# Sums stages: each edge tile gathered once into a ring of 32 tiles, node rows spilled to DRAM meanwhile

### What is the reference?

```
def _L1_gnn_ref(h, ..., src, dst):
    z = h @ W1                       # per head
    e = leaky(a . [z[src], z[dst]])
    alpha = segment_softmax(e, dst)
    h = elu(segment_sum(alpha * z[src], dst))   # 4 heads; then the same with W2, 1 head
...
xn = _layernorm(x)
x = x + _L1_gnn_ref(xn, src, dst, ...) + _L1_mix_ref(xn[None], ...)[0]
```

### Which lines change?

The 196 distinct tiles are gathered once each, in 98 gather batches (392 indirect DMAs per stage, 440 before), into a ring of 32 tiles. A visit finds its tile in the ring by a register: visit number minus window, modulo 32. Since the two visits of a slot can use any two tiles of the ring, the multiplication becomes two instructions of 512 elements a partition with offsets worked out in registers, and five slots' windows, not four, are loaded at the loop's head. A slot still waits for the gather batch of its own number, as long as there is one. The gather indices of the distinct tiles are made in `prepare` (a load, a conversion, four transposes, a copy, a store) and loaded over `k.src` at the end of the first odds stage. The ring takes room in SBUF that the MixingKeys buffers had: those are placed in `k.x`, whose 3.3 MB are stored to DRAM at the end of the first odds stage and loaded back in the first sums stage, after the last MixingKeys matmul (slot 105 of 110); the stage ends only when they are back.

```
+RING = 32
+NGR = ET // BP
 # prepare
+                sp.dma_start(linear[:, :], k.src_pad[0:ET, :].rearrange("(r t) e -> r (t e)", t=BP)).then_inc(linear_in, 16)
...
+                sp.wait_ge(tile_src_ready, 2)
+                sp.dma_start(k.tile_src_dram, tile_src[:, :]).then_inc(tile_src_out, 16)
...
+                sp.wait_ge(tile_src_out, 16)
...
+def tile_gather(pool, k, t, s, table, rows_free):
...
+    def run(half, turn, count, more):
+        u = turn % 2
+        pool.wait_ge(s.index_ready, half + 1)
+        for n in range(count):
+
+            after(pool, rows_free, half * DEEP + n - DEEP + 1)
+            if n == DEEP - 1 and more:
+                index_load(half + 1, 1 - u)
+            pool.sem_inc(s.fence, 1)
+            for m in range(BATCH):
+                at = n * BATCH + m
+                pool.indirect_dma_start(t.rows[:, turn * DEEP * BATCH + at, :], None, table,
+                                        bass.IndirectOffsetOnAxis(ap=t.index[:, u, at:at + 1], axis=0)).then_inc(s.rows_in[n], 16)
...
 # MixingKeys
+        spare = self.k.x.rearrange("p t c -> p (t c)")
...
+        self.centred = piece(0, 4, h=HK)
+        self.square = piece(4, 4, h=HK)
...
+        sp.wait_ge(self.whole_psum, 1)
+        sp.dma_start(self.k.x.rearrange("p t c -> p (t c)"), self.k.x_dram).then_inc(self.x_in, 16)
+        sp.wait_ge(self.x_in, 16)
 # edge_odds, SyncE, after its loop
+                if first:
+                    sp.dma_start(k.src[:, 0:NGR * BATCH], k.tile_src_dram[:, 0:NGR * BATCH]).then_inc(tile_src_in, 16)
+                    sp.dma_start(k.x_dram, k.x.rearrange("p t c -> p (t c)")).then_inc(x_out, 16)
+                    sp.wait_ge(tile_src_in, 16)
+                    sp.wait_ge(x_out, 16)
 # edge_sums
-        t.rows = sb("rows", [P, DEEP, BATCH, C])
+        t.rows = sb("rows", [P, RING * SUB, C])
...
-                edge_gather(pool, k, t, s, table, s.weighted_ready)
+                tile_gather(pool, k, t, s, table, s.weighted_ready)
...
                 def slot(b, u, i, windows):
-                    dv.wait_ge(s.rows_in[u], (i + 1) * 16 * BATCH)
+                    if not isinstance(b, int) or b < NGR:
+                        dv.wait_ge(s.rows_in[u], (i + 1) * 16 * BATCH)
                     after(dv, s.summed, b - 1)
-                    dv.tensor_tensor(t.weighted[:, u % 2, :, 0:C].rearrange("p m (h d) -> p m h d", h=H),
-                                     t.rows[:, u, :, :].rearrange("p m (h d) -> p m h d", h=H),
-                                     spread(k.odds[:, bass.ds(b * BATCH, BATCH), 0:H], 3, C // H), ALU.mult).then_inc(s.weighted_ready, 1)
+                    for m in range(BP):
+                        tile = (BP * b + m - windows[BP + m]) & (RING - 1)
+                        ins = dv.tensor_tensor(t.weighted[:, u % 2, m * SUB:(m + 1) * SUB, 0:C].rearrange("p m (h d) -> p m h d", h=H),
+                                               t.rows[:, bass.ds(tile * SUB, SUB), :].rearrange("p m (h d) -> p m h d", h=H),
+                                               spread(k.odds[:, bass.ds(b * BATCH + m * SUB, SUB), 0:H], 3, C // H), ALU.mult)
+                    ins.then_inc(s.weighted_ready, 1)
                     if real(b, 1):
                         edge_add(dv, b - 1, u + 3, windows, k, t, s, W)
                     mix.vector(dv, i, u)
-                edge_loop(dv, slot, k, -1, until=NT)
+                edge_loop(dv, slot, k, -1, until=NT - 1, both=1)
```

More of the change, by code:

```diff
@@ L156, in prepare @@
         low = sb("low", [PB, BLK, EW], I32)
+        linear = sb("linear", [NGR, BATCH * P], I32)
+        linear_f = sb("linear_f", [NGR, BATCH * P])
+        tile_src = sb("tile_src", [P, -(-NGR // DEEP) * DEEP * BATCH], I32)
         wide = sb("wide", [NT, NP], I32)
@@ L160, in prepare @@
         pT = ps("pT", [P, 2, 512])
+        pL = ps("pL", [P, BATCH, NGR])
+        linear_in, linear_ready, linear_turned = sem("linear_in"), sem("linear_ready"), sem("linear_turned")
+        tile_src_ready, tile_src_out = sem("tile_src_ready"), sem("tile_src_out")
         tails_set, padded, edges_in, x_in = sem("tails_set"), sem("padded"), sem("edges_in"), sem("x_in")
@@ L268, in _ @@
                 dv.tensor_copy(k.rows[:, :, 0, :], low[:, :, :]).then_inc(rows_kept, 1)
+                dv.memset(tile_src[:, NGR * BATCH:], 0).then_inc(tile_src_ready, 1)
+                dv.wait_ge(linear_in, 16)
+                dv.tensor_copy(linear_f[:, :], linear[:, :]).then_inc(linear_ready, 1)
                 dv.wait_ge(wide_in, 16)
@@ L277, in _ @@
                         dv.tensor_copy(pairs, pT[:, n, b * EW:(b + 1) * EW].rearrange("p (s i) -> p s i", s=SUB)[:, :, 0:PB]).then_inc(dve, 1)
+                dv.wait_ge(linear_turned, BATCH)
+                dv.tensor_copy(tile_src.rearrange("p (r c) -> p c r", c=BATCH)[:, :, 0:NGR], pL[:, :, :]).then_inc(tile_src_ready, 1)
             @block.tensor
@@ L290, in _ @@
                                          k.ident[0:PB, 0:PB]).then_inc(turned, 1)
+                pe.wait_ge(linear_ready, 1)
+                for m in range(BATCH):
+                    pe.transpose(pL[:, m, :], linear_f[:, m * P:(m + 1) * P], k.ident[0:NGR, 0:NGR]).then_inc(linear_turned, 1)
 def normalise(dv, g, source, s, t):
@@ L513, in edge_gather, with index_load, steps @@
         pool.wait_ge(s.rows_in[u], 16 * BATCH * len(range(u, NBR, DEEP)))
+def tile_gather(pool, k, t, s, table, rows_free):
+    assert ET % BP == 0 and RING - (NT - 1) >= BP * DEEP and RING % (BP * DEEP) == 0
+    HALVES, TURNS = -(-NGR // DEEP), RING // (BP * DEEP)
+    def index_load(half, u):
+        pool.sem_inc(s.fence, 1)
+        pool.tensor_copy(t.index[:, u, :], k.src[:, bass.ds(half * DEEP * BATCH, DEEP * BATCH)]).then_inc(s.index_ready, 1)
+    def run(half, turn, count, more):
[5 more added lines that the diff above has]
+                index_load(half + 1, 1 - u)
+            pool.sem_inc(s.fence, 1)
+            for m in range(BATCH):
+                at = n * BATCH + m
+                pool.indirect_dma_start(t.rows[:, turn * DEEP * BATCH + at, :], None, table,
+                                        bass.IndirectOffsetOnAxis(ap=t.index[:, u, at:at + 1], axis=0)).then_inc(s.rows_in[n], 16)
+    def steps(i):
+        for turn in range(TURNS):
+            run(TURNS * i + turn, turn, DEEP, True)
+    index_load(0, 0)
+    loop(pool, (HALVES - 1) // TURNS, steps)
+    for half in range((HALVES - 1) // TURNS * TURNS, HALVES):
+        run(half, half % TURNS, min(DEEP, NGR - half * DEEP), half + 1 < HALVES)
+    for u in range(DEEP):
+        pool.wait_ge(s.rows_in[u], 16 * BATCH * len(range(u, NGR, DEEP)))
 def edge_near(ac, b, u, k, t, s):
@@ L580, in edge_add, with edge_loop @@
         dv.tensor_tensor(into, into, t.p_sum[:, c:c + 1, 0:width], ALU.add).then_inc(s.added, 1)
-def edge_loop(eng, slot, k=None, ahead=0, until=NBR // DEEP):
+def edge_loop(eng, slot, k=None, ahead=0, until=NBR // DEEP, both=0):
     def steps(i):
@@ L587, in steps @@
         missing = -first if isinstance(first, int) and first < 0 else 0
-        windows = [None] * BP * missing + (list(windows_of(eng, k, first + missing, DEEP - missing)) if k else [None] * BP * DEEP)
+        windows = [None] * BP * missing + (list(windows_of(eng, k, first + missing, DEEP + both - missing)) if k else [None] * BP * DEEP)
         for u in range(DEEP if not isinstance(i, int) else min(DEEP, NBR - i * DEEP)):
-            slot(i * DEEP + u, u, i, windows[u * BP:(u + 1) * BP])
+            slot(i * DEEP + u, u, i, windows[u * BP:(u + 1 + both) * BP])
     loop(eng, until, steps)
@@ L1586, in place, with piece @@
         self.w = sb("mix_w", [P, KC, W])
-        self.xT = sb("mix_xT", [P, KC, P])
-        self.small = [sb(f"mix_{name}", [P, HK]) for name in ("total", "mean", "var", "vareps", "root", "rstd", "factor")]
[L1589 to L1595, removed]
+        spare = self.k.x.rearrange("p t c -> p (t c)")
+        def piece(at, count, **split):
+            at, count = at * 256, count * 256
+            (name, size), = split.items()
+            return spare[:, at:at + count].rearrange(f"p ({name} n) -> p {name} n", **split)
+        self.xT = piece(24, 1, c=KC)
+        self.small = [sb(f"mix_{name}", [P, HK]) for name in ("total", "mean", "var", "vareps", "root", "rstd", "factor")]
+        self.centred = piece(0, 4, h=HK)
+        self.square = piece(4, 4, h=HK)
+        self.kv = spare[:, 8 * 256:12 * 256]
+        self.zeros = spare[:, 12 * 256:14 * 256]
+        self.sums = piece(14, 2, c=PAIRS)
+        self.wq, self.wo = piece(16, 4, c=PAIRS), piece(20, 4, c=PAIRS)
+        self.inner = piece(4, 4, c=PAIRS)
+        self.x_in = sem("mix_x_in")
         self.banks = ps("mix_banks", [P, W])
@@ L1831, in edge_odds @@
         SPLITS = 10
+        tile_src_in, x_out = sem("tile_src_in"), sem("x_out")
         with nc.Block() as block:
@@ L2716, in program @@
```

(2 more changed lines are left out.)

### What does the profiler show before the change?

How to read it: one execution, slowest core, us unless ns; L and a number is a source line. 1 busy time by engine, 2 the same in 40 slices (tenths; PEclk the granted TensorE clock), 3 DMA queues, 4 the chain that set the end, 5 groups by cost and what they waited for, 6 DMA issues and landing times. The chain is left out here.

```text
span 4539.9 us, 64822 instructions
## 1 busy us (share of the span) xinstructions
PE 3259.1 (72%) x17445; PEld 2344.1 (52%) x17446; DVE 2304.4 (51%) x3995; ACT 1544.8 (34%) x3523; POOL 1604.7 (35%) x1581
## 2 busy tenths in 40 slices
PE   5888787669978879999868566666545666641993
PEld 2466666338856657777657344444343444431662
DVE  3588888875542212222359765555574444351333
ACT  1344444105532212222249444444103444420330
POOL 1177777000001100000000377777006777724004
PEclk9999999889989989999965688888656676755996
DMA  3366666110020000000025233333262333352113
GB/s 117 127 190 193 189 193 192 55 38 13 6 79 1 0 1 1 0 0 0 5 84 176 91 94 93 91 90 93 70 223 84 100 100 100 101 172 90 55 59 105
DMA packets 194938, 393.76 MB, mean 87 GB/s; under 512 B 35481, under 2 KB 96136, under 8 KB 194824
## 3 DMA queue, kind: packets, MB, share of 16 engines
q0 software_dynamic: 82432, 244.34, 18.7%
q1 hardware_dynamic: 112424, 148.40, 10.0%
HBM read 344.22 MB, written 48.79 MB: 87 GB/s over the span
## 5 line engine op out<-in xcount | busy, mean ns | idle before, releaser
L502 POOL DMA_INDIRECT sums_rows<-z_table,sums_index x880 | 923.4, 1049 | 261.5 <-issue 251.0
L568 PE MATMUL sums_p_sum<-sums_weighted,sums_hot 128*128 128x260 f32 (+1 forms) x1760 | 584.7, 491 | 440.7 <-DVE sums_weighted L2136 382.3
L568 PEld LDWEIGHTS sums_p_sum<-sums_weighted,sums_hot 128*128 128x128 f32 x1760 | 416.9, 246 | 596.7 <-issue 506.9
L502 POOL DMA_INDIRECT attend_first_rows<-kv_table,attend_first_index x440 | 452.1, 1028 | 130.8 <-issue 125.5
L2136 DVE TENSOR_TENSOR sums_weighted<-sums_rows,second_odds 128x1024 f32<-128x1024 f32 x220 | 270.2, 1228 | 410.1 <-DMA sums_rows<-z_table,sums_index 210.1
L557 PE MATMUL attend_first_p_look<-first_node,attend_first_hotT 128*128 x888 | 227.1, 400 | 125.4 <-DVE attend_first_product L667 124.8
L521 ACT ACTIVATE sums_distance<-kept_lane,edges_rel 128x128 f32<-128x128 f32 x888 | 283.3, 389 | 3.1 <-PEq L124 1.7
L1375 ACT ACTIVATE experts_act<-experts_pW,experts_offset,experts_scale 128x640 f32<-128x640 f32 x160 | 141.4, 884 | 409.3 <-PE experts_pW L1422 409.3
L1337 DVE SCALAR_TENSOR_TENSOR experts_y<-experts_pS,experts_gate,experts_y 128x256 f32<-128x256 f32 x200 | 96.8, 484 | 348.0 <-PE experts_pS L1446 348.0
L557 PEld LDWEIGHTS attend_first_p_look<-first_node,attend_first_hotT 128*128 128x128 f32 x888 | 163.9, 194 | 188.1 <-issue 169.1
L2023 PE MATMUL odds_banks<-odds_es_parts,odds_hots 128*128 128x100 bf16 (+1 forms) x2688 | 183.6, 231 | 96.2 <-DVE odds_hots L1871 60.5
(11 more groups left out here) (413 smaller groups left out, 6037.7 us busy)
## 6 DMA issues: line engine op xcount, KB each, us to landing
odds_cast<-rows_dram SPq DMA_DIRECT2D x224, 256.0 KB
sums_rows<-z_table,sums_index POOLq DMA_INDIRECT x880
mix_qkv<-project_first_outs SPq DMA_DIRECT2D x25, 384.0 KB, 2.5
slots<-route_zeros SPq DMA_DIRECT2D x60, 128.0 KB
slot_experts_rows<-slots SPq DMA_DIRECT2D x60, 128.0 KB
results<-slot_experts_y SPq DMA_DIRECT2D x58, 128.0 KB
attend_first_rows<-kv_table,attend_first_index POOLq DMA_INDIRECT x440, 3.7
kv_table<-project_first_outs SPq DMA_DIRECT2D x25, 256.0 KB, 2.0
```

The lines of the kernel that those rows point to most:

```text
L502: pool.indirect_dma_start(t.rows[:, n, m, :], None, table, bass.IndirectOffsetOnAxis(ap=t.index[:, u, at:at + 1], axis=0)).then_inc(s.rows ...
L568: ins = pe.matmul(t.p_sum[:, u % 2 * BP + m, 0:width], t.hot[:, u % DEEP, c, :], t.weighted[:, u % 2, c, 0:width], start=n == 0, stop=n == ...
```

### How long did it take before?

| | |
|---|---|
| time, median of 3 runs (lowest to highest) | 4554.81 us (4551.16 to 4564.52) |
| the profiled execution's own time, its span | 4541.79 us, 4539.9 us |
| busy: PE, DVE, ACT, POOL | 72%, 51%, 34%, 35% |
| L502 POOL, gathers of both sums stages | 880, busy 923.4 us, idle before them 261.5 us (issue 251.0) |
| L2136 DVE, multiplication, 128x1024 | 220, 1228 ns each |
| L580 DVE, addition into the sums, 128x260 | 440, 422 ns each |
| L568 PE, one-hot matmul | 1760, 491 ns each |

### What did the forecast say?

Gathers on GpSimd were taken to bound the second sums stage, the VectorE and TensorE round the first. Terms -18 - 6 + 25 + 3 + 3 = +7 us gave 4562 us, range 4528 to 4600.

### Faster or slower?

The kernel needs nearly the same time, 0.28% more.

The changed kernel takes 4565.3 us (median of 16 runs, 4560.0 to 4579.6) against 4554.7 us before (16 runs, 4543.9 to 4564.5): 1.0028 times the time before, 95% interval 1.0019 to 1.0038. It is slower, by just under 0.3%. Its profiled execution has a span of 4558.1 us against 4539.9 us.

What follows compares the result with a forecast made beforehand.

Steps and rivals of the forecast that it cites:

- the register work: First sums stage, loop's head: registers for two more windows and eight ring offsets, partly hidden, estimated 0.6 us more a round.
- the reload of the node rows: Loading the node rows back near the first sums stage's end may stick out by 3 us.
- the gathers pace the second stage and not the first: Sums stages: GpSimd's gathers, 5.2 us a slot, set the second's pace; the first follows its 23.4 us VectorE and TensorE round.
- a slot still waits for the batch of its own number: Both sums stages: dropping 12 of 110 gather batches moves nothing before slot 98.
- The second stage's term: Second sums stage: the last 12 slots run without gathers at 3.7 us, not 5.2, saving 18 us.
- The halves: First sums stage: four multiplications a round in halves, estimated 0.1 us more each; 10 us if only they cost.
- The first stage's loss: First sums stage: 1.0 us more on each of 25 rounds, 25 us lost; slots behind the rounds gain about 6.
- The small terms: Outside the rounds: index store about 3 us, node-row reload 3 us, spill hidden.
- the index work in the preparation: The index store in prepare adds about 3 us.
- The spill: Storing the node rows to DRAM hides behind the odds stage, at no cost.
- The strongest way to the other side: First sums stage: register work hides under running instructions, only the halves cost, 10 us; time about 4538 us.

### Why was the prediction right, and which of its terms were wrong?

The forecast was no clear change, 4562 us (7 more than before), and 4565.3 were measured (11 more). The main cause: the cut from 110 to 98 gather batches saves 29 us in the two sums stages (10.2 and 18.4), and finding the tiles in the ring costs more than that. The multiplications in halves cost 20 us (10.4 and 9.7); the register work costs 28 in the first stage and gives 10 back in the second. That the total came within 4 us of the forecast is partly luck: the first stage lost 12 us more than forecast, the reload of the node rows nothing where 3 were put, and the errors of the second stage cancel.

A slot is two visits of a tile, a round four slots with one window's MixingKeys work between them. The runs, each with one part more than the one above it, take apart the stages (us from first gather to last addition, from one trace each; the last column is from repeated runs):

| kernel | first stage | second stage | time against before |
|---|---|---|---|
| before | 633.2 | 583.8 | 1 |
| 98 gather batches, not 110 | 623.0 | 565.4 | 0.9947 (0.9930 to 0.9963) |
| and multiplications in halves | 633.4 | 575.1 | 0.9982 (0.9968 to 0.9995) |
| and ring, MixingKeys buffers in the node rows, index store, spill | 636.8 | 575.2 | 0.9986 (0.9970 to 1.0001) |
| and the fifth slot's windows loaded | 649.0 | 569.5 | 0.9989 (0.9979 to 1.0000) |
| and ring addresses from registers: the change | 664.4 | 565.3 | 1.0028 (1.0019 to 1.0038) |

By the last column the steps are -24, +16, +2, +1 and +18 us, each uncertain by some 7 to 10 us, so the loads of the windows show in the trace of the first stage and not in the whole time alone; with the addresses, the register work is clear of noise (4552.1 to 4565.3 us).

1. That the gathers pace the second stage and not the first was right. With the cut alone the second stage became 18 us shorter, the first 10, and the first's round of four slots stayed at 23.0 us (23.1 before). In the changed kernel GpSimd even waits for VectorE in the first stage, 37 times. The reading that told it was the number of multiplications that waited for a gather: 84 of 110 in one stage, 12 in the other.

2. That a slot still waits for the batch of its own number, so that dropping the last 12 of 110 batches gains only behind slot 98, was right. In the second stage 58.2 us pass from the last gather to the last addition (3970.6 to 4028.9), where 8.9 us did before. The 12 slots take (58.2 - 8.9) / 12 = 4.1 us each, where 3.7 were estimated and a gather batch takes 5.2. With the cut alone, without halves and registers, 52.0 us passed there, 3.6 us a slot.

3. The second stage's term, -18 us, was met at -18.5, but by errors that cancel. The cut alone gives -18. The halves, which were put at no cost there, take back 10: the gathers, which set the pace there, rise from 1002 to 1024 ns in the mean, 9 us over 392 of them. The register work, which was put at nothing there as well, gives 10 again: VectorE comes later, hardly waits for gathers any more (18 times, not 73), and the gathers are shorter. The gathers of the second stage, without the register work and then with it (busy us, mean ns of one | idle time before):

```profile
L556 POOL DMA_INDIRECT sums_rows<-z_table,sums_index x392 | 400.6, 1022 | 116.5 <-issue 111.8 <-POOL sums_index L543 4.7
```

```profile
L556 POOL DMA_INDIRECT sums_rows<-z_table,sums_index x392 | 386.3, 986 | 116.5 <-issue 111.8 <-POOL sums_index L543 4.7
```

36 ns less for each of 392 gathers is 14 us of GpSimd's time. The traces show where they come from. Without the register work 97 gathers of the stage start while a multiplication runs and last 1248 ns in the mean; with it 80 do, and last 1134 ns. All others last about 948 ns in both. The excess over 948 ns is 29 us and 15 us. No run moved VectorE's start without other changes, so that the delay causes it is read from these traces.

4. The first stage's loss was forecast by its mechanism but too small: +19 us in all (25 lost on the rounds, 6 gained behind them), and +31 were measured (35 lost over 24 rounds of 1.45 us more, 4 gained behind them). The mis-sized term is the register work, 0.6 us a round by estimate. Loading two more windows took the first stage from 636.8 to 649.0 us, the ring addresses from there to 664.4: 27.6 us together, 1.06 us for each round of four slots (24.56 - 23.50). The idle time at the loop's head shows it directly, 3.6 us before, 4.6 with the windows, 5.0 with both. Of these 1.45 us at the head 1.06 reached the round; VectorE's waits for TensorE became 0.6 us shorter. The estimate went below the row that it had: a head of 3.6 us for eight windows, 0.45 each, gives 0.9 us for two, and 1.0 were measured. It counted part of the work as hidden under running instructions, but VectorE stands idle at the head while it loads. The halves came out as summed, 10.4 us measured for 0.1 us x 4 x 25, though not for that reason alone: a multiplication grew by 0.06 us, not 0.1, VectorE's busy time by 0.25 us a round, and its wait for TensorE ahead of `sums_mix_total` from 2.90 to 3.09 us made up most of the rest of the 0.42 us by which the round grew.

5. The small terms: the index work in the preparation, the store above all, delays the next stage by 3.6 us (3 forecast). The first line is before, the other three are the change:

```profile
36.16 0.83 SPq L374 DMA_DIRECT2D project_first_w<-in_w_first_dram  x2
```

```profile
35.94 0.82 DVE L294 CAST prepare_tile_src<-prepare_pL 128x392 int32<-128x392 f32 x1
36.78 0.35 SPq L206 DMA_DIRECT2D tile_src_dram<-prepare_tile_src  x1
39.78 0.83 SPq L394 DMA_DIRECT2D project_first_w<-in_w_first_dram  x2
```

The reload of the node rows costs nothing (3 forecast): it is issued at 3208.68 us and takes 10.2 us to land, before the last addition. The spill hides as forecast: its store is issued at 2517.1 us and lands within 11.6 us, long before the first gather at 2560.3.

```profile
3208.68 0.34 SPq L1675 DMA_DIRECT2D kept_x<-x_dram  x1
...
3223.65 1.00 DVE L634 TENSOR_TENSOR edges_sums<-edges_sums,sums_p_sum 128x260 f32 x2 [0.93 <-PE sums_p_sum L622]
```

```profile
kept_x<-x_dram SPq DMA_DIRECT2D x1, 3200.0 KB, 10.2
```

6. The strongest way to the other side, register work that hides and 4538 us, did not come: the register work does not hide. Nor does the figure follow from the forecast's own terms: 4562 us less the 15 us for the registers is 4547. With all register work taken away the kernel took 4552.1 us; the halves' 10 us in the second stage, which no term had, account for more than that difference.

The granted clock of TensorE explains nothing of the first stage's loss: from 2570 to 3200 us it was 0.86 before and 0.85 changed. In the second stage (3450 to 3960 us) it was 0.71 without the register work and 0.75 with it, but the gathers ran at the same distances in both (116.5 us idle between them), and from the last gather to the last addition the kernel with the higher clock took longer, 58.2 us against 53.9.

### What carries over to other kernels?

Ask of each stage which wait ends last before taking work from an engine: two stages of the same code were paced by different engines here, and cutting the gathers helped fully in one and almost only behind the last round in the other. A cut that needs the operand's place from a register pays for it on the engine that does the looking up; where that engine closes the round, the 11% fewer gathers were worth 10 us and the registers cost 28. Price register loads and address arithmetic from the idle time at an existing loop's head, per value loaded (here 0.45 us by the old head, 0.5 measured), and count them as exposed until a trace shows that they hide; here 1.06 us of 1.45 a round came through.

### What did the runs show of the hardware that was not expected?

A register is dear at a loop's head: two more windows made VectorE start 1.0 us later (3.57 to 4.56 us), 0.5 us for each. The records of VectorE's queue show what that consists of. The first line is of the kernel without register work (eight windows at a head), the others are of the kernel with the fifth slot's windows (ten):

```profile
L601 DVEq TENSOR_LOAD <-edges_win x28: 842/1846/1860, 2571.6 to 3197.0; - x28
```

```profile
L601 DVEq FUSED_REGOPS  x260: 183/183/190, 2596.1 to 3188.7; - x130
L601 DVEq SEQ_ASSERT  x260: 23/23/33, 2596.4 to 3188.9; - x130
L601 DVEq TENSOR_LOAD <-edges_win x26: 2281/2286/2307, 2593.8 to 3183.9; - x26
```

One load fetches all windows of a head from SBUF, and it takes 1.85 us for eight and 2.29 us for ten: 0.22 us a window. Behind it each window brings a register operation and an assertion, 0.28 us from one such pair to the next. Two windows make 2 x (0.22 + 0.28) = 1.0 us, and more than half of it is not the load. The Trainium skill, in "Runtime: NRT & Kernel Launch", section "Instruction fetch mechanics", puts a TENSOR_LOAD at about 200 ns for each register; the 0.22 us of these rows agree.

A gather that is issued while VectorE multiplies lasts longer. The second stage before the change:

```profile
3705.17 0.95 POOL L502 DMA_INDIRECT sums_rows<-z_table,sums_index  x1 [0.30 <-issue]
...
3706.42 0.95 POOL L502 DMA_INDIRECT sums_rows<-z_table,sums_index  x1 [0.30 <-issue]
...
3706.86 1.23 DVE L2136 TENSOR_TENSOR sums_weighted<-sums_rows,second_odds 128x1024 f32<-128x1024 f32 x1 [4.41 <-issue]
3707.67 1.23 POOL L502 DMA_INDIRECT sums_rows<-z_table,sums_index  x1 [0.30 <-issue]
...
3709.20 0.94 POOL L502 DMA_INDIRECT sums_rows<-z_table,sums_index  x1 [0.30 <-issue]
```

The gather issued at 3707.67 us starts inside the multiplication and takes 1.23 us, its neighbours 0.94 and 0.95. Where a landing gather releases the multiplication, a later gather keeps falling under it; when VectorE runs late, the gathers of that stage take 986 ns in the mean, not 1022. It is not this one place: in the whole second stage before, the 109 gathers that start inside a multiplication last 1153 ns in the mean, the other 331 about 948, and the 38 among these that start inside another VectorE instruction 946. No run took this apart by itself, so the mechanism is read from the traces only. The Trainium skill, in "SBUF — State Buffer", section "Who interferes with whom", says that a VectorE instruction with two SBUF inputs contends with a GpSimd instruction that reads SBUF and not with one that only writes, and infers that such a multiplication leaves descriptor writing alone; the rows here show a gather slowed by some 0.3 us under it. An indirect gather of this kernel takes its indices from a tile in SBUF (`sums_index`), so the first of the two statements may be the one that applies; no run separates them.
